# Group norm statistics taken with the image columns on partitions, and their rows made by a product inside the second stage

## What was changed

The sums of squares are copied, and a product with a column of ones turns them into one value per image column, with the columns on partitions. The sums come from a reduction of `yw` along its tokens. A product with the block matrix "quad" averages both over the groups of four columns, and mean and 1/std are then single columns, not rows. The rows that later steps need (`mr_bc`) come from one product of ones with two diagonal matrices, which TensorE takes up before the fourth unit of stage two; 1/scale (`std`) is then a reciprocal of the row of scale. The product that places the sums of squares by token is kept and moved behind the group average. The diff begins with the list of VectorE's PSUM units, where "s12t" and "sum" go and "s2w", "s1t", "group" (2), "s2t" and "rows_gn" come, and with the number of links, 65 before and 59 after; both are cut here.

```diff
...
@@ -459,24 +459,32 @@
 
 
 
-                n = VU("s12t")
+                n = VU("s2w")
+                pe.wait_ge(vec_done.sem, vec_done.emptied(b, VU("s2")))
+                for i in range(4):
+                    last = mm(V(n)[:, 0:1], s2s[:, N * i:N * i + N], ones[:, 0:1], start=i == 0, stop=i == 3)
+                last.then_inc(vec_full.sem, 1)
+                n = VU("s1t")
                 pe.wait_ge(act_done.sem, act_done.emptied(b, AU("st1", 31)))
-                pe.wait_ge(vec_done.sem, vec_done.free(b, n))
-                tr(V(n)[:, 0:N], yw[:, 0, :], ident)
-                pe.wait_ge(vec_done.sem, vec_done.emptied(b, VU("s2")))
+                tr(V(n)[:, 0:N], yw[:, 0, :], ident).then_inc(vec_full.sem, 1)
+                n = VU("group", 1)
+                pe.wait_ge(vec_done.sem, vec_done.emptied(b, VU("s2w")))
+                mm(V(n)[:, 0:2], K("quad"), gs[:, 0:2], start=True, stop=True).then_inc(vec_full.sem, 2)
+                n = VU("s2t")
                 pe.wait_ge(place_in.sem, place_in.at(b, 16))
                 for i in range(4):
-                    last = mm(V(n)[:, N:2 * N], place[:, N * i:N * i + N], s2s[:, N * i:N * i + N], start=i == 0, stop=i == 3)
+                    last = mm(V(n)[:, 0:N], place[:, N * i:N * i + N], s2s[:, N * i:N * i + N], start=i == 0, stop=i == 3)
                 last.then_inc(vec_full.sem, 1)
-
-                n = VU("sum")
-                pe.wait_ge(vec_done.sem, vec_done.emptied(b, VU("s12t")))
-                mm(V(n)[:, 0:2 * N], ones, s12[:, :], start=True, stop=True).then_inc(vec_full.sem, 1)
 
 
 
                 pe.wait_ge(fw_ready.sem, fw_ready.at(b, 1))
                 for u in range(8):
+                    if u == 3:
+                        n = VU("rows_gn")
+                        pe.wait_ge(gn_ready.sem, gn_ready.at(b, 1))
+                        pe.wait_ge(vec_done.sem, vec_done.free(b, n))
+                        mm(V(n)[:, 0:2 * N], ones, diag[:, :], start=True, stop=True).then_inc(vec_full.sem, 1)
                     n = AU("st2", u)
                     pe.wait_ge(act_done.sem, act_done.free(b, n))
                     for j in range(2):
@@ -935,7 +943,10 @@
                             act.wait_ge(stored.sem, stored.at(b, 16))
                         nc.scalar.activation(yw[:, :, 4 * u:4 * u + 4].rearrange("p a t -> p t a"),
                              A(n)[:, :].rearrange("p (t a) -> p t a", t=4)[:, :, 0:65], ACT.Copy).then_inc(act_done.sem, 1)
-                square_root(32)
+                roots[0] += 1
+                act.wait_ge(root_ask.sem, root_ask.at(b, roots[0]))
+                nc.scalar.activation(root[:, 0:1], root[:, 0:1], ACT.Sqrt, bias=sm[:, 63:64], scale=-1.0)\
+                    .then_inc(root_got.sem, 1)
                 square_root(1)
                 for u in range(8):
                     act.wait_ge(act_full.sem, act_full.full(b, AU("st2", u)))
@@ -1294,32 +1305,36 @@
                 dve.wait_ge(vec_full.sem, vec_full.full(b, VU("s2")))
                 v.tensor_copy(s2s, V(VU("s2"))[:, :]).then_inc(vec_done.sem, 1)
                 s1, s2 = s12[:, 0:N], s12[:, N:2 * N]
-                n = VU("s12t")
+
+
+                dve.wait_ge(act_done.sem, act_done.emptied(b, AU("st1", 31)))
+                link(red(gs[:, 0:1], yw[:, 0, :], AX.X, ALU.add))
+                link(ts(gs[:, 0:1], gs[:, 0:1], N / L0, None, ALU.mult))
+                n = VU("s2w")
                 dve.wait_ge(vec_full.sem, vec_full.full(b, n))
-                ts(s1, V(n)[:, 0:N], N / L0, None, ALU.mult)
-                link_done(v.tensor_copy(s2, V(n)[:, N:2 * N]), n)
-
-                n = VU("sum")
+                v.tensor_copy(gs[:, 1:2], V(n)[:, 0:1]).then_inc(vec_done.sem, 1)
+                n = VU("s1t")
                 dve.wait_ge(vec_full.sem, vec_full.full(b, n))
-                link_done(red(gs[:, 0:64], V(n)[:, 0:256].rearrange("p (g q) -> p g q", q=4), AX.X, ALU.add), n)
-                link(ts(gs[:, 0:64], gs[:, 0:64], 1.0 / (4 * HW), None, ALU.mult))
-                link(tt(gs[:, 64:96], gs[:, 0:32], gs[:, 0:32], ALU.mult))
-                tt(root[:, 0:32], gs[:, 32:64], gs[:, 64:96], ALU.subtract).then_inc(root_ask.sem, 1)
+                ts(s1, V(n)[:, 0:N], N / L0, None, ALU.mult).then_inc(vec_done.sem, 1)
+                n = VU("group", 1)
+                dve.wait_ge(vec_full.sem, vec_full.full(b, n))
+                ts(sm[:, 10:11], V(n)[:, 0:1], 128.0 / 16 / HW, None, ALU.mult)
+                ts(gs[:, 2:4], V(n)[:, 0:2], 1.0 / HW, None, ALU.mult).then_inc(vec_done.sem, 2)
+                dve.wait_ge(vec_done.sem, vec_done.emptied(b, n))
+                stt(root[:, 0:1], gs[:, 2:3], gs[:, 2:3], gs[:, 3:4], ALU.mult, ALU.subtract).then_inc(root_ask.sem, 1)
+                ts(diag[:, 0:N], ident, gs[:, 2:3], None, ALU.mult)
+                link(ts(yw[:, 0, :], yw[:, 0, :], sm[:, 10:11], None, ALU.subtract))
+                inverse_root(sm[:, 11:12], 1)
+                ts(fws[:, :], K("fw"), sm[:, 11:12], None, ALU.mult).then_inc(fw_ready.sem, 1)
+                ts(diag[:, N:2 * N], ident, sm[:, 11:12], None, ALU.mult).then_inc(gn_ready.sem, 1)
+                n = VU("s2t")
+                dve.wait_ge(vec_full.sem, vec_full.full(b, n))
+                v.tensor_copy(s2, V(n)[:, 0:N]).then_inc(vec_done.sem, 1)
+                n = VU("rows_gn")
                 mean, rstd = mr_bc[:, 0:N], mr_bc[:, N:2 * N]
-                link(v.tensor_copy(mean.rearrange("p (g q) -> p g q", q=4), bc(gs[:, 0:32], 2, 4)))
-                inverse_root(gs[:, 64:96], 32)
-                v.tensor_copy(rstd.rearrange("p (g q) -> p g q", q=4), bc(gs[:, 64:96], 2, 4)).then_inc(gn_ready.sem, 1)
-                dve.wait_ge(gn_ready.sem, gn_ready.at(b, 1))
-
-                link(tt(tq[:, :], mean, ident, ALU.mult))
-                link(red(sm[:, 10:11], tq[:, :], AX.X, ALU.add))
-                link(tt(tu[:, :], rstd, ident, ALU.mult))
-                link(red(sm[:, 11:12], tu[:, :], AX.X, ALU.add))
-                link(ts(sm[:, 10:11], sm[:, 10:11], 128.0 / 16, None, ALU.mult))
-                link(ts(fws[:, :], K("fw"), sm[:, 11:12], None, ALU.mult))
-                dve.wait_ge(act_done.sem, act_done.emptied(b, AU("st1", 31)))
-                ts(yw[:, 0, :], yw[:, 0, :], sm[:, 10:11], None, ALU.subtract).then_inc(fw_ready.sem, 1)
-                v.tensor_copy(std[:, :].rearrange("p (g q) -> p g q", q=4), bc(root[:, 0:32], 2, 4))
+                dve.wait_ge(vec_full.sem, vec_full.full(b, n))
+                link_done(v.tensor_copy(mr_bc[:, :], V(n)[:, 0:2 * N]), n)
+                v.reciprocal(std[:, :], rstd)
 
                 link(stt(tq[:, :], mean, -128.0, s1, ALU.mult, ALU.add))
                 link(tt(tu[:, :], s1, tq[:, :], ALU.add))
```

More of the change, by code:

```diff
@@ L113 @@
             ("x2t", 32), ("abx", 8), ("af", 4), ("lead", LEAD), ("znt", 4), ("zz", 32)])
-VU = Units([("s2", 1), ("s12t", 1), ("sum", 1), ("sbc", 1), ("xft", 4), ("gram", 1), ("rh", 4), ("sc", 2), ("wh", 8), ("u", 2), ("bsum", 1), ("fy", 4), ("inv0", 8), ("mean", 1), ("y", 16),
+VU = Units([("s2", 1), ("s2w", 1), ("s1t", 1), ("group", 2), ("s2t", 1), ("rows_gn", 1), ("sbc", 1), ("xft", 4), ("gram", 1), ("rh", 4), ("sc", 2), ("wh", 8), ("u", 2), ("bsum", 1), ("fy", 4), ("inv0", 8), ("mean", 1), ("y", 16),
             ("rows", 2), ("o0", 2), ("var0", 1), ("inv1", 8), ("h1t", 32), ("zh", 4), ("hc", 2), ("hm", 4), ("o1", 2), ("var1", 1),
@@ L206, in bc @@
     return v.to_broadcast(shape)
-DVE_STEPS = 65
+DVE_STEPS = 59
 def build(nc, x, const, places, cols, vec, proj, kernels_dram, out):
```

## The computation

```python
def _gn(v, G=32, eps=1e-5):
    g = v.reshape(B_, H_, W_, G, C_ // G)
    m = jnp.mean(g, axis=(1, 2, 4), keepdims=True)
    s = jnp.var(g, axis=(1, 2, 4), keepdims=True)
    return ((g - m) / jnp.sqrt(s + eps)).reshape(v.shape)
...
# layer 0: a Fourier-space attention over the 128 images ("tokens") of x
def instance_norm(x, w=None, b=None):
    mu = jnp.mean(x, axis=(-2, -1), keepdims=True)
    var = jnp.var(x, axis=(-2, -1), keepdims=True)
    y = (x - mu) * jax.lax.rsqrt(var + EPS)
...
tokens = x.reshape(b * C, 1, H, W)
tok_n = instance_norm(tokens, norm1_w, norm1_b)
k = fno_layer(tok_n, kqv_wr[0], ...)          # rfft2, mode weights, irfft2, plus a skip
...
x = x + _L0_conv_ref(_gn(x), ...)
x = x + _L1_conv_ref(_gn(x), ...)             # layer 1: gated triangle product
```

## The kernel as it stood

| | |
|---|---|
| median of 3 runs | 997.22 us (990.21 to 997.88) |
| profiled execution, its own time | 994.54 us |
| its span | 992.8 us |
| PE busy | 843.4 us (85%) |
| DVE busy | 523.2 us (53%) |
| ACT busy | 513.7 us (52%) |
| granted TensorE clock, mean | 0.942 of full speed |

### One profiled run, no edit

How to read it: one execution, slowest core, us unless ns; L and a number is a source line. 1 busy time by engine, 2 the same in 40 slices (tenths; PEclk the granted TensorE clock), 3 DMA queues, 4 the chain that set the end, 5 groups by cost and what they waited for, 6 DMA issues and landing times.

```text
span 992.8 us, 17612 instructions
## 1 busy us (share of the span) xinstructions
PE 843.4 (85%) x6452; PEld 564.1 (57%) x6452; DVE 523.2 (53%) x936; ACT 513.7 (52%) x950; POOL 77.3 (8%) x64
## 2 busy tenths in 40 slices
PE   6969989679978986889889899978898889768994
PEld 4828765355545544277776578534555465533884
DVE  5954555733337569535610544557223655885365
ACT  4823446267753559344367353552776155764531
POOL 0000000001100000003620000000011000000066
PEclk9979999799998999799989899998999989889997
DMA  8674000008630000013478600000466000000034
GB/s 237 206 315 163 2 1 1 0 6 151 113 73 1 12 1 1 1 44 112 171 236 314 286 1 2 2 1 1 83 131 116 12 2 1 1 1 1 1 139 202
DMA packets 41577, 77.93 MB, mean 78 GB/s; under 512 B 1424, under 2 KB 34448, under 8 KB 35088
## 3 DMA queue, kind: packets, MB, share of 16 engines
q1 hardware_dynamic: 39184, 59.96, 16.7%
q0 software_dynamic: 2304, 16.78, 9.1%
HBM read 56.55 MB, written 20.19 MB: 77 GB/s over the span
## 4 chain that ended last, share of the span: by engine, by line
PE 48%; issue 27%; DVE 12%; ACT 8%; POOL 3%; DMA 1%; POOLq 0%; DVEq 0%; SPq 0%; ACTq 0%
PE bank_a L430 6%; PE bank_v L430 4%; PE bank_v L669 4%; ACT big L1045 3%; PE bank_a L426 3%; PE bank_v L595 3%; PE bank_a L453 3%; POOL big L1133 3%; PE bank_v L854 2%; PE bank_a L486 2%; DVE big L1555 2%; PE bank_a L577 1%; PE bank_v L563 1%; ACT big L1042 1%; PE bank_v L426 1%
## 5 line engine op out<-in xcount | busy, mean ns | idle before, releaser
L1524 DVE COPY h1w<-bank_v 128x512 f32<-128x512 f32 x64 | 39.8, 684 | 104.3 <-PE bank_v L694 104.3
L1133 POOL TENSOR_TENSOR big<-big 128x512 f32<-128x512 f32 x44 | 63.1, 1458 | 384.2 <-DVE big L1621 384.2
L775 PE MATMUL bank_a<-cst,big 128*128 128x128 f32 x256 | 43.0, 306 | 23.7 <-DVE big L1555 22.2
L1458 DVE BATCH_NORM_STATS2 bn<-big 128x6 f32<-128x512 f32 x64 | 44.4, 694 | 35.2 <-ACT big L1059 19.5
L1621 DVE TENSOR_TENSOR big<-bank_a,big 128x512 f32<-128x512 f32 x64 | 40.9, 684 | 38.9 <-PE bank_a L886 38.9
L1042 ACT ACTIVATE big<-bank_a,sm 128x512 f32<-128x512 f32 x64 | 43.5, 680 | 33.5 <-PE bank_a L430 33.5
L430 PE MATMUL bank_a<-big,m1s 128*128 128x512 f32 x128 | 59.2, 605 | 0.0
L1009 ACT ACTIVATE za<-big 128x512 f32<-128x512 f32 x64 | 40.4, 631 | 35.1 <-DVE big L1442 17.0
L1126 POOL DMA_DIRECT2D big<-x x16 | 14.0, 874 | 526.6 <-ACT big L1045 526.6
L775 PEld LDWEIGHTS bank_a<-cst,big 128*128 128x128 f32 x256 | 31.1, 154 | 36.7 <-issue 18.7
L1045 ACT ACTIVATE big<-big,sm 128x512 f32<-128x512 f32 x64 | 51.7, 808 | 0.0
(11 more groups left out here) (396 smaller groups left out, 1889.5 us busy)
## 6 DMA issues: line engine op xcount, KB each, us to landing
big<-x SPq DMA_DIRECT2D x16, 1024.0 KB, 16.9
big<-x POOLq DMA_DIRECT2D x16, 1024.0 KB, 7.9
out<-big SPq DMA_DIRECT2D x16, 1024.0 KB, 3.9
za<-x SPq DMA_DIRECT2D x16, 512.0 KB, 3.9
zb<-x SPq DMA_DIRECT2D x16, 512.0 KB, 4.2
head_tables<-big SPq DMA_DIRECT2D x1, 3328.0 KB, 28.3
big<-head_tables SPq DMA_DIRECT2D x1, 3328.0 KB, 12.0
col<-cols SPq DMA_DIRECT2D x1, 869.0 KB, 4.8
```

Source lines behind the costliest of these rows:

```text
L775: last = tr(A(n)[:, N * j:N * j + N], big2[:, at:at + N], ident)
L1133: tt(dst, dst, tile_rows(big1, g), ALU.add).then_inc(out_pool.sem, 1)
L1458: ins = v.bn_stats(bn[:, 6 * g:6 * g + 6], src[:, TILE * g:TILE * g + TILE])
```

## Timing with the edit

New time over old: 1.0104, so slower.

The changed kernel takes 1006.98 us (median of 6 runs, 1000.37 to 1007.59) against 995.52 us for the kernel before in the same measurement (6 runs, 990.21 to 997.88). The ratio is 1.0104, with a 95% interval of 1.0068 to 1.0140, which is 10.4 us slower (6.8 to 13.9); the two medians lie 11.5 us apart, inside that interval. The forecast was 1003 us, 994 to 1010. The profiled execution took 1003.84 us, 3.1 us less than the median of its kernel; that of the kernel before took 994.54 us, 1.0 us less than its median.

What follows compares the result with a forecast made beforehand. One chain between stages one and two, on which every engine waits, was taken to set the end; per image -3.0 to -3.5 plus 5.5 to 8 us, about +7 in all on 997, gave 1003 us, 994 to 1010.

Steps and rivals of the forecast that it cites:

- The early start: Between stage one's last transform and stage two's first product: shorter chain starts stage two 3.5 us earlier, 3.0 in second image.
- The wait: Inside stage two: tiles first emptied about 11 us after its start, while TensorE with four banks stops after about 7.
- The last four units: End of stage two: they start near 11.5 us and need 3.5 to 6 us, depending on whether the clock has dropped.
- The sum: Per image, early start and stage two together: -3.0 to -3.5 plus 5.5 to 8, about +3.5 us; +7 in all.
- The way to the other side: Stage two: shorter idling keeps the clock high, first three units shrink by 2.5 us, 2 us won per image, 993 us.

Runs made afterwards that it cites:

- the four kernels with the new statistics: Changed kernel (1.0104), and it with tiles emptied before the token root (0.9963), rows' product ahead of the first unit (0.9992), or reciprocal behind the root's asking (1.0063).

## Afterwards

### Why the prediction was right, and where its sizes were off

The main cause of the 10.4 us: in ScalarE's order the square root of the token variance stands before the first tile of stage two is emptied. The changed kernel asks for that root only 8.8 and 9.8 us after the stage begins (3.2 before), since the rows that its links need come from a product queued behind the third unit. The four banks are full after 5.2 and 6.1 us, so TensorE stands idle for 4.65 us in each image and then goes on at a mean clock of 0.58 and 0.70. With the root moved behind the emptying of the tiles, and nothing else altered, the kernel took 992.35 us, 0.37% under the kernel before. In the kernel before, with the root merely asked 5.5 us later, the time rose to 1007.29 us, 1.09% over it, with none of the new statistics.

- **The early start.** The forecast said that stage two would begin 3.5 us earlier in the first image and 3.0 in the second. It was 3.8 (from 9.13 to 5.36 us behind the copy of the sums of squares) and 3.5 (from 7.69 to 4.16). Right, a little low. The start stays as early when the wait is removed, and the kernel is then 0.37% faster than before.
- **The wait.** The forecast had the first tile emptied about 11 us after the start, TensorE out of banks after about 7, and the fifth unit starting near 11.5, so 4.5 us of idle time. Measured: 9.2 and 10.1, 5.2 and 6.1, 9.9 and 10.8, and 4.65 us idle in both. The mechanism and the idle time were right; the points in time were 1 to 2 us too late. The units were priced as at the lower clock throughout (about 7 us for four, that is 0.43 us for each of 16 products), while the granted clock was 0.84 and 0.72 over them; and the way from the product of the rows to the first emptied tile took 5.7 us, where the forecast left 6 to 7.
- **The last four units.** The forecast gave 3.5 to 6 us, depending on whether the clock had dropped. They and the short remainder behind them took 6.5 and 5.4 us, at clocks of 0.58 and 0.70. It had dropped in both images.
- **The sum.** Forecast: 3.5 us per image, 7 in all. In the two profiles the stage and its lead-in cost 2.8 us more in the first image and 3.5 in the second, 6.35 together: the start 7.3 us earlier, the idle time 9.3 us, and 4.4 us more of busy time in the stage. The sum holds for the stage; that the total is 10.4 is not explained by it.
- **The time and the chances.** The forecast of 1003 us lies 4.0 us under the measured 1006.98. It adds 6 to 7 us to a base of 997, and the base measured 995.52 with more runs, so the change was forecast about 4 us too small; 7 us lies at the lower end of the measured interval (6.8 to 13.9). "Within 1%" had been given 0.72 and "slower by over 1%" 0.23; the ratio of 1.0104 lies just on the less likely side, and its interval (1.0068 to 1.0140) holds both.
- **What the stage doesn't account for.** The forecast put everything outside the stage at nothing. The two profiles lie 9.3 us apart: 6.35 in the stage and its lead-in, 3.0 in the rest. One inverse transform of the second image, at a clock of 0.78 where the kernel before had 1.00, is 2.5 us longer by itself. It is not what makes the loss: with the root moved behind the tiles, and the loss gone, the same transform was as slow and the rest 2.8 us longer than before's. With the root only delayed, and no new product or reduction, the rest was 3.3 us longer. Still, what the ratios show beyond the stage is 4.0, 1.1, 4.1 and 2.6 us in the four kernels with the new statistics and 0.1 us in the one without them that has the delayed root. Each of these five rests on one profile and carries an interval of 3 to 4 us to either side, so whether the new statistics cost a little elsewhere stays open.
- **The way to the other side** was that shorter idling would keep TensorE's clock high, for 993 us. That did not happen in the changed kernel, whose stage ran at the lower level for a part of the time both before and after the wait. With the wait taken away the stage ran at a mean clock of 0.84 in the first image and 1.00 in the second, and the time was 992.35 us: in the second image the way was open, but for the wait; in the first the clock was still partly low.

The Trainium skill, "Perfetto Trace Analysis", section "Tensor Engine Instruction (MATMUL, LD_WEIGHTS)", says that VectorE and ScalarE execute strictly in the order of their queue. The trace agrees: four tiles of the second image stood ready from 555.03 us on, and ScalarE, idle for 10.76 us, took the first at 559.04, right behind the root.

### What to carry to other kernels

An engine's program order is a dependency that the dataflow doesn't show: whatever stands ahead of an engine's evictions in its queue must not come to depend on something that the producer makes later. When a value is moved from ahead of a stage into its middle, count the banks, find which unit first needs one emptied, and follow the emptying engine's queue back from there; here moving the root behind the emptying of the tiles was worth 1.4% (a ratio to the kernel before of 0.9963 against 1.0104). A gain at the start of a stage is only kept if nothing that the stage waits for in its middle comes later: here the product of the rows moved ahead of the stage took the loss away as well (0.9992).

### What the runs showed of the hardware that was not expected

More work for TensorE in the gap ahead of stage two went with a higher clock there in one image of two, and it did not settle the clock of the stage behind it. In the second image the changed kernel gave TensorE 2.58 us of work in a lead-in of 4.16 us, and the granted clock was 1.00 over it; in the kernel before it was 2.05 us of work in 7.69, at 0.81. In the first image it was 0.52 against 0.53, with 4.59 us of work in 5.36 against 3.30 in 9.13. And of six passes with this lead-in (three kernels, two images each) only one ran its first three units at the upper level, in 2.79 us; the others took 3.58 to 4.67 us.

VectorE's reciprocal is dear by the element: 0.95 us for 128x128, where a multiplication of that shape takes 0.29, though on 128x1 both take 0.16. The Trainium skill, "VectorE: DVE Perf Modes", section "First, the fixed hardware budget", says that the reciprocal is an iterative division repeated 8 times. The trace shows it as the slower operation, by 3.3 times at this shape; no run here shows the repeats themselves.

The clock's low stretches move between runs of nearly the same program: 83 products of an untouched stage took 13.0 us or 15.5 to 15.7 us, so in this kernel a stage's length in a single profile is read together with its granted clock before up to 2.7 us of difference are put down to a change.
